# A Macaron block on one core: bias constants, abel terms and the causal mask handled differently

## What was changed

Bias constants: two casting copies at the start put them into DRAM in the operands' type; eight loads into `qT` and `kZ` are issued by ScalarE in the first expert pass, two more after it. Abel terms: they stand in SBUF beside the parts of `kZ` that hold no constants yet (layer 0) or any more (layer 1); the GELU of layer 0 is taken when the routing evacuates the term, its store to DRAM stays; in layer 1 the eight terms are loaded back at the start of the expert pass. The eight pair sums of layer 1 get buffers of their own, and their loads are issued one after the other. GpSimd also takes the pair sums of chunks 1 and 2 of layer 0 and 2 and 5 of layer 1. The mask of the second score pass is a product on TensorE, added to the scores before the exponential, and the selects on GpSimd are gone. GpSimd's roots are taken for four columns at a time where the other four are not wanted yet.

```diff
+POOL_SUMS = [(0, c) for c in range(1, CH)] + [(1, 2), (1, 5)]
+DVE_SUMS = [(0, 0)] + [(1, c) for c in range(CH) if (1, c) not in POOL_SUMS]
+EARLY_LOADS = 3
...
+        with nc.sbuf_tensor("kZ0", [P, NH, SEQ], FP32R) as kZ_0, nc.sbuf_tensor("kZ1", [P, NH, SEQ], FP32R) as kZ_1:
+            kZ = [kZ_0, kZ_1]
+        beside_kZ = [sb(f"beside_kZ{i}", [P, NH * SEQ]) for i in range(2)]
+        ab_all = [beside_kZ[1][:, (CH + c) * SEQ:(CH + c + 1) * SEQ].rearrange("p (t d) -> p t d", t=NT) for c in range(CH)]
+        last_sums = [beside_kZ[0][:, c * 2 * NT * ROW:(c + 1) * 2 * NT * ROW].rearrange("p (t k n) -> p t k n", t=NT, k=2)
+                     for c in range(CH - 1)] + [sums[0][:, :, :, :]]
...
 # SP
             def keep_abel(g):
                 wait(sp, abel_biased, g)
                 layer, c = divmod(g, CH)
+                if layer == 0:
+                    sp.dma_start(abel_act[SEQ * c:SEQ * (c + 1), :].rearrange("(t p) d -> p t d", p=P), ab_all[c]).then_inc(ab_stored, 16)
+                else:
+                    sp.dma_start(abel_in[SEQ * c:SEQ * (c + 1), :].rearrange("(t p) d -> p t d", p=P),
+                                 ab_in.rearrange("p (t d) -> p t d", t=NT)).then_inc(abel_kept, 16)
...
                     for t, start in enumerate(starts):
                         sp.dma_start(xg[q % X_BUFS][:, t, :],
                                      z_rows[layer][bass.ds(start, P), :]).then_inc(x_in[q % X_BUFS], 16)
-                    if q == X_BUFS - 1:
-                        load_abel(layer, 0)
-                        load_abel(layer, 1)
-                    if q >= X_BUFS + 4 and q % 2 == 0:
-                        store_abel(layer, (q - X_BUFS - 4) // 2)
+                    if layer and q == X_BUFS - 1:
+                        sp.wait_ge(abel_kept, 16 * (CH - 1))
+                        for c in range(EARLY_LOADS):
+                            load_abel(c, 0)
+                    if layer and q == X_BUFS:
+                        for c in range(EARLY_LOADS, CH - 1):
+                            load_abel(c, 1)
...
+            for c in range(CH):
+                load_sums(1, c)
+            for c in range(CH):
+                x_done(sp, 1, c)
+                sp.dma_start(ov[:, NT * c:NT * (c + 1), :], xs(c)).then_inc(stored, 16)
...
 # GpSimd
+            pool.dma_start(bias_q_r, bias_q_c).then_inc(bias_cast, 16)
+            pool.dma_start(bias_k_r, bias_k_c).then_inc(bias_cast, 16)
...
-            for u in range(2):
-                pool.dma_start(qT[u][:, :, :], bias_q_c).then_inc(bias_in, 16)
-                for q in range(NQ):
-                    pool.dma_start(kZ[u][:, NG * q:NG * q + NG, :],
-                                   bias_k_c[:, q:q + 1, :].to_broadcast([P, NG, SEQ])).then_inc(bias_in, 16)
...
-            def triangle(b, t, q):
-                wait(pool, exp_ok, b, UNITS * t + 5 * (q // 2 + 1))
...
             def batch(b, u, first, later):
-                triangle(b, 0, 0)
-                if b >= 2:
-                    send_z(CH + b - 2, (1,))
-                triangle(b, 0, 2)
...
 # ScalarE
             def abel_bias(g):
                 wait(act, routed, g, 1)
-                if g:
-                    wait(act, abel_kept, g - 1)
+                if g < CH:
+                    a_(ab_all[g].rearrange("p (b t) d -> p b t d", b=2), ps_al[:, :, :, 0:D], ACT.Gelu).then_inc(abel_biased.sem, 1)
+                    return
...
+                def load_bias(n):
+                    if n < 2:
+                        act.dma_start(qT[n][:, :, :].bitcast(FP32), bias_q_r.bitcast(FP32)).then_inc(bias_in, 16)
+                    else:
+                        u, q = divmod(n - 2, NQ)
+                        act.dma_start(kZ[u][:, NG * q:NG * q + NG, :].bitcast(FP32),
+                                      bias_k_r[:, q:q + 1, :].bitcast(FP32).to_broadcast([P, NG, SEQ])).then_inc(bias_in, 16)
...
-                    if p % 4 == 1 and p >= 5:
+                    if layer and p % 4 == 1 and p >= 5:
                         abel((p - 5) // 4)
+                    if layer == 0 and p % 4 == 2:
+                        if p == 2:
+                            act.wait_ge(bias_cast, 32)
+                        if p < 32:
+                            load_bias(p // 4)
                 h_out_(PAIRS - 1)
+                if layer == 0:
+                    wait(act, abel_added, 0)
+                    act.wait_ge(ab_stored, 16 * CH)
+                    load_bias(2 * NQ)
+                    load_bias(2 * NQ + 1)
...
 # TensorE, scores
                 if kind == "full":
-                    last = keys_rows(bank_[:, :], 0, head, True)
+                    keys_rows(bank_[:, :], 0, head, True)
                 elif kind == "mixed":
                     keys_rows(bank_[:, 0:P], 3, head, True)
-                    last = keys_rows(bank_[:, P:4 * P], 1, head, True)
+                    keys_rows(bank_[:, P:4 * P], 1, head, False)
                 else:
                     keys_rows(bank_[:, 0:2 * P], 2, head, True)
-                    last = keys_rows(bank_[:, 2 * P:4 * P], 2, head + NG, True)
-                last.then_inc(b_scores.sem, 1)
+                    keys_rows(bank_[:, 2 * P:4 * P], 2, head + NG, False)
+                masks(bank_, kind, mask_kq, (0, 0, 0)).then_inc(b_scores.sem, 1)
...
             def values(b, u, t, kb):
-                pe.wait_ge(exp_ok.sem, exp_ok.value(b, UNITS * (t + 1)))
-                pe.wait_ge(triangle_ok.sem, triangle_ok.value(b, MASK_OPS * t + 4 + (0, 1, 2, 1)[kb]))
                 if kb == 0:
+                    pe.wait_ge(exp_ok.sem, exp_ok.value(b, UNITS * (t + 1)))
```

More of the change, by code:

```diff
@@ L216, in macaron_block @@
         z1 = sb("z1", [P, CH, NT])
-        z2, thg, gate = (sb(n, [P, NT]) for n in ("z2", "thg", "gate"))
+        gate = sb("gate", [P, CH, NT])
+        z2 = thg = gate
         work = sb("work", [P, 3 * SEQ])
@@ L267, in macaron_block @@
         ys = [piece(NT, ROW) for _ in range(Y_BUFS)]
-        ab_pre = [piece(NT, D) for _ in range(2)]
-        ab = [piece(NT, D) for _ in range(2)]
+        skip = [piece(NT, D) for _ in range(2)]
         taken[0] = 0
@@ L301, in macaron_block, with terms @@
         qT = [sb(f"qT{i}", [P, NG, SEQ], FP32R) for i in range(2)]
-        kZ = [sb(f"kZ{i}", [P, NH, SEQ], FP32R) for i in range(2)]
+        with nc.sbuf_tensor("kZ0", [P, NH, SEQ], FP32R) as kZ_0, nc.sbuf_tensor("kZ1", [P, NH, SEQ], FP32R) as kZ_1:
[4 more added lines that the diff above has]
+                     for c in range(CH - 1)] + [sums[0][:, :, :, :]]
+        def terms(layer, c):
+            if layer == 0:
+                i = sums_turn(c)[0]
+                return sums[i], ab_c[i]
+            return last_sums[c], ab_all[c]
         vA = [sb(f"vA{i}", [P, NT, NH, HD + 1]) for i in range(2)]
@@ L403, in macaron_block @@
         ab_loaded = [sem(f"ab_loaded{i}") for i in range(2)]
-        ab_ok = Steps(sem("ab_ok"), CH)
-        ab_stored = [sem(f"ab_stored{i}") for i in range(2)]
+        ab_ok = Steps(sem("ab_ok"), 1)
+        ab_stored = sem("ab_stored")
+        bias_cast = sem("bias_cast")
         abel_added = Steps(sem("abel_added"), 10 * CH)
         sums_in = [sem(f"sums_in{i}") for i in range(3)]
+        last_sums_in = [sem(f"last_sums_in{c}") for c in range(CH)]
         summed = Steps(sem("summed"), 3)
@@ L464, in x_done, with operands @@
         def x_done(engine, layer, c):
-            if layer == 0 and c >= 3:
-                wait(engine, combined, c - 3)
+            if (layer, c) in POOL_SUMS:
+                wait(engine, combined, POOL_SUMS.index((layer, c)))
             else:
-                wait(engine, x_final, c if layer == 0 else 3 + c)
+                wait(engine, x_final, DVE_SUMS.index((layer, c)))
         def y_sent_up_to(engine, layer, q):
             engine.wait_ge(y_sent[q % Y_BUFS], 16 * NT * (layer * (QUADS // Y_BUFS) + q // Y_BUFS + 1))
-        def ab_stored_up_to(engine, layer, c):
-            engine.wait_ge(ab_stored[c % 2], 16 * (layer * (CH // 2) + c // 2 + 1))
         def sums_in_up_to(engine, layer, c):
-            i, n = sums_turn(layer, c)
-            engine.wait_ge(sums_in[i], 32 * n)
-            return i
+            if layer == 0:
+                i, n = sums_turn(c)
+                engine.wait_ge(sums_in[i], 32 * n)
+            else:
+                engine.wait_ge(last_sums_in[c], 16)
+        def operands(engine, b, u, h):
+            if early(b, 1):
+                engine.wait_ge(bias_in, 2 * 16 * (1 + NQ))
+                engine.wait_ge(att_cst, 1)
+            else:
+                wait(engine, b_scores, b - 2, UNITS * HALF * (h + 1))
+            wait(engine, qk_split, b)
+            groups = slice(HALF * h, HALF * (h + 1))
+            engine.dma_start(qT[u][ROW_MAX:ROW_MAX + 2 * NQ, groups, :].bitcast(FP32),
+                         zeros_max.bitcast(FP32).unsqueeze(1)
```

(77 more changed lines are left out.)

228 lines of the change are left out of this document (90 added, 138 removed).

## What the kernel has to compute

```python
x = x + 0.5 * ffn(layernorm(x), ...)
x = x + attn(layernorm(x), ...)      # 16 heads of 8, ALiBi bias, causal mask
x = x + 0.5 * ffn(layernorm(x), ...)

def ffn(x):
    xn = layernorm(x) * ln_gamma + ln_beta
    abel_out = gelu(xn @ abel_w + abel_b)
    w_dense = softmax over the top 2 of 8 logits xn @ moe_gate_w + moe_gate_b
    moe_out = sum_e w_dense_e * (gelu(xn @ ew1[e] + eb1[e]) @ ew2[e] + eb2[e])
    for i in range(3):
        moe_out = moe_out @ expm(gens[i])
    gate = sigmoid(concat(abel_out, moe_out) @ gc_w + gc_b)
    return x + abel_out * (1 - gate) + moe_out * gate
```

## The kernel as it stood

| | us | PE busy in it, us |
|---|---|---|
| median of 3 executions | 1058.13 (1057.09 to 1061.19) | |
| the profiled execution | 1046.67 | |
| its span | 1044.9 | 744.3 |
| to 176 us: loads, routing of layer 0 | 176 | 84.9 |
| 176 to 320: experts of layer 0 | 144 | 118.44 |
| 320 to 372: way into attention | 52 | 17.7 |
| 372 to 816: attention | 444 | 393.77 |
| 816 to 865: way into the experts of layer 1 | 49 | 14.35 |
| 865 to 1006: experts of layer 1 | 141 | 115.23 |
| 1006 to 1045: the closing sums | 39 | 0 |

### Its profile

How to read it: one execution, slowest core, us unless ns; L and a number is a source line. 1 busy time by engine, 2 the same in 40 slices (tenths; PEclk the granted TensorE clock), 3 DMA queues, 4 the chain that set the end, 5 groups by cost and what they waited for, 6 DMA issues and landing times.

```text
span 1044.9 us, 16910 instructions
## 1 busy us (share of the span) xinstructions
PE 744.3 (71%) x5087; PEld 539.3 (52%) x5087; DVE 529.2 (51%) x1860; ACT 401.2 (38%) x758; POOL 477.4 (46%) x574
## 2 busy tenths in 40 slices
PE   2437654979791388999898989998987517888820
PEld 1426553867671255565565646564644316767620
DVE  6445361233344497676676767675741230433446
ACT  3133101443340114656363645555555314433410
POOL 6645450455463105253746547363635432555530
PEclk9568775998895688999999989999998757998975
DMA  9931112333433212211313040303000223343338
GB/s 299 326 122 49 53 48 57 105 99 83 113 94 109 56 39 66 53 45 45 84 37 92 20 106 4 84 15 82 16 24 11 72 58 95 83 116 102 112 102 252
DMA packets 97665, 89.53 MB, mean 86 GB/s; under 512 B 12257, under 2 KB 80524, under 8 KB 97292
## 3 DMA queue, kind: packets, MB, share of 16 engines
q1 hardware_dynamic: 82208, 58.20, 21.4%
q0 software_dynamic: 13248, 28.89, 8.8%
q10 hardware_dynamic: 2124, 1.37, 0.6%
HBM read 45.89 MB, written 31.03 MB: 74 GB/s over the span
## 4 chain that ended last, share of the span: by engine, by line
PE 40%; DVE 16%; issue 11%; DMA 9%; POOL 7%; SPq 7%; ACT 6%; another core or an unknown queue 3%; DVEq 0%; POOLq 0%; ACTq 0%
PE bank L2058 6%; PE bank L2033 6%; PE bank L1986 5%; PE bank L1900 4%; PE bank L1873 4%; DMA arena<-abel_in 3%; DMA y_rows<-arena 2%; SPq L585 2%; ACT arena L1036 2%; PE bank L1885 2%; DVE mx L1560 2%; SPq L536 1%; PE pair L1820 1%; POOL y_rows L739 1%
## 5 line engine op out<-in xcount | busy, mean ns | idle before, releaser
L1036 ACT ACTIVATE arena<-bank 128x512 f32<-128x512 f32 x320 | 185.2, 600 | 175.4 <-PE bank L2033 153.2
L739 POOL DMA_INDIRECT y_rows<-arena x144 | 147.9, 1027 | 167.5 <-DVE arena L1472 137.6
L789 POOL TENSOR_SCALAR_AFFINE_SELECT arena<-arena 128x256 f32<-128x256 f32 (+1 forms) x192 | 89.6, 490 | 230.8 <-ACT arena L1036 228.4
L2033 PE MATMUL bank<-qT,kZ 128*128 128x512 f32 (+3 forms) x512 | 160.4, 385 | 19.2 <-ACT arena L1036 16.7
L1986 PE MATMUL bank<-kZ,qT 128*128 128x512 f32 (+3 forms) x512 | 150.2, 363 | 27.5 <-DMA kZ<-oT 15.9
L1472 DVE TENSOR_SCALAR arena<-bank,arena 128x132 f32<-128x132 f32 x144 | 44.5, 350 | 201.5 <-PE bank L1902 178.8
L1986 PEld LDWEIGHTS bank<-kZ,qT 128*128 128x128 f32 x512 | 90.6, 202 | 73.5 <-issue 26.8
L1560 DVE TENSOR_REDUCE mx<-bank 128x1 f32<-128x512 f32 x128 | 87.3, 682 | 49.6 <-PE bank L1960 43.6
L2033 PEld LDWEIGHTS bank<-qT,kZ 128*128 128x128 f32 x512 | 87.5, 203 | 43.0 <-ACT arena L1036 29.1
L1873 PE MATMUL bank<-w,arena 128*128 x288 | 94.4, 424 | 13.1 <-issue 12.7
L2058 PE MATMUL bank<-arena,vA 128*9 128x512 f32 (+3 forms) x1024 | 95.1, 451 | 11.6 <-issue 6.4
(11 more groups left out here) (264 smaller groups left out, 1372.6 us busy)
## 6 DMA issues: line engine op xcount, KB each, us to landing
arena<-z_rows SPq DMA_DIRECT2D x144, 66.0 KB
kZ<-in_bias_k POOLq DMA_DIRECT2D x8, 1024.0 KB
qT<-parts SPq DMA_DIRECT2D x42, 128.0 KB
kZ<-parts SPq DMA_DIRECT2D x168, 32.0 KB
sums<-y_rows SPq DMA_DIRECT2D x9, 528.0 KB
abel_in<-work SPq DMA_DIRECT2D x16, 256.0 KB
arena<-abel_in SPq DMA_DIRECT2D x16, 256.0 KB
abel_act<-arena SPq DMA_DIRECT2D x16, 256.0 KB
```

The lines of the kernel that those rows point to most:

```text
L739: g_.indirect_dma_start(y_rows[layer], bass.IndirectOffsetOnAxis(xg[q % X_BUFS][:, t, Z_PLACE:Z_PLACE + 1].bitcast(I32), 0), ys[q % Y_BUFS ...
L789: g_.affine_select(out=cut, in_=cut, compare_op=ALU.is_ge, fill=0.0, base=0, pattern=[[0, 2], [0, blocks], [1, P]], channel_multiplier=-1) ...
L1036: a_(dst, src, ACT.Exp).then_inc(exp_ok.sem, 1)
L2033: return mm(outp, kZ[u][:, h, lo:lo + P], qT[u][:, t, lo:SEQ], start=start, stop=True, skip_group_check=(kind != "full"))
```

## Timing with the edit

The kernel now needs 2.8% less time.

The kernel takes 1025.23 us (median of 10 executions, 1018.62 to 1034.03) where the one before takes 1055.29 us (1048.56 to 1062.25). The ratio is 0.972, with a 95% interval from 0.968 to 0.976: 30 us faster by the medians. One execution of each was profiled, with spans of 1026.4 and 1044.9 us. They differ by only 18.5 us, because the profiled execution of before, 1046.67 us, lies about 9 us under the median of its kernel, and that of the changed kernel, 1028.65 us, 3 us above.

The account below looks back on a forecast made before the run. It took TensorE to become the limit in the expert passes and counted it busy 394 of 444 us in attention. Its terms, -20 - 8 - 12 + 8 - 10 = -42, gave 1016 us, range 985 to 1043.

Parts of the forecast that it names:

- five terms: Whole kernel: start -20, first expert pass -8, second -12, attention +8, closing sums -10 us; sum -42.
- the expert passes: Both expert passes: without ScalarE's 23.5 and 21.6 us waits for abel loads TensorE becomes the limit; minus 8 and 12 us.
- attention: Attention: added mask products cost 30 us, late exponentials and GpSimd latency come back; net plus 8 us.
- the start: Before the first expert pass: moved bias loads and own term buffers remove ScalarE waits, squarings keep running; minus 20 us.
- the closing sums: Closing sums, 39 us: all eight loads leave at once and the abel terms are in place; minus 10 us.
- 4 us: First expert pass: 8 MB of bias loads now compete, so 8 us taken there against 12 in the second.
- The first wait: Start: ScalarE waits 13.9 us for a send of expert rows while ten 1 MB bias constants are queued on GpSimd's DMA.
- The second wait: Start: ScalarE waits 22.6 us in three places before evacuating the abel term, read as waiting for the previous term's store.
- 30 us of products: Attention: 40 more mask products per batch on TensorE, 3.8 us per batch, 30 us in all.
- 22 that come back: Attention: 16.7 us of waits on late exponentials and about 5 us of GpSimd latency at the end come back.
- late exponentials: Attention: 16.7 us of waits, fed by GpSimd's late pair sums through ScalarE's tanh, were to come back.

## Review

### Why the prediction was right, and where its terms were wrong

The forecast was 1016 us within 985 to 1043, made of five terms that sum to minus 42; 1025.2 us was measured, minus 30 by the medians. The terms for the expert passes and for attention hold. Those for the start and for the closing sums came to about half or less, and a stage without a term took 10 to 11 us back; that the total still lies well inside the range owes something to a wide range and to passes that gave a little more than was counted.

**The main cause: the abel terms no longer hold up the expert passes.** The forecast took 8 and 12 us for the two passes; they are 12 and 10 to 14 us shorter. Before, ScalarE waited 23.5 and 21.6 us there for abel loads that were issued two ahead, behind waits on SyncE, and TensorE waited for ScalarE's copies. With only the order of the loads of layer 1 put back, ScalarE's wait was again 18.9 us, that pass went from 132.8 and 128.9 us (two executions) to 141.3, and the kernel from 1025 and 1023 to 1036 us. For the pass of layer 0 the cause is argued from this, since no run put its loads back. The gain has two parts. TensorE's waits for ScalarE fell from 9.6 to 3.6 and 5.2 us in the first pass and from 9.4 to 2.8 and 5.1 in the second. And TensorE was busy 6 us less in the first and 3 to 5 us less in the second with the same 792 matmuls, at a mean granted clock of 0.94 to 0.96 in place of 0.90 and 0.92. The forecast, by which TensorE becomes the limit, had no term for the clock. How much of that part comes from the waits isn't shown: with the loads paced again, a window in which TensorE was busy 5.25 of 8 us was followed by one at 0.60, but three shorter waits were not, and a pass without any such wait was also granted 0.91 once and took 137.4 us. The 8 MB of bias loads that now run in the first pass, for which the forecast kept 4 us, cost nothing: with the loads moved back to the start, the pass took 132.6 us against 131.9 and 131.7.

**The start: one wait worth half its length, the other read wrongly.** The forecast took 20 us of two waits of ScalarE; the start got 7.5 to 9 us shorter. The first wait, 13.9 us for the write of a chunk's token rows behind the bias loads, is real: with eight of the loads put back at the start it returned as 14.5 us. That kernel's start was only 2.5 to 3.9 us longer, but it also left out a casting copy at the head and so had a lead of 3.8 to 3.9 us; from the second abel term, behind the copies, to the first expert rows it took 130.6 us, against 131.1 before and 122.7 and 124.3 in the changed kernel. So the loads cost 6.4 to 7.9 us, about half of the wait, and moving them is nearly all that the start gained. The second wait, 22.6 us before the abel term, was ascribed to the store of the term before, where the profile showed no releaser. With that store no longer waited for, ScalarE still waits 40.8 us at this place where it waited 48.1 in all (the 22.6, and 25.5 put down to VectorE's routing logits). Its longest piece is 14.7 us in every execution, before and after, and the one profile that names a releaser for it names those logits. This part of the 20 us gave next to nothing. At the head of the start two things without a term nearly cancel: with the casting copies VectorE waits for x until 19.55 us, where its second statistics began at 16.29 before, and GpSimd's roots for half of the columns take 4.18 us in place of 8.05.

**Attention: the forecast of a small loss holds.** It was 30 us of products against 22 that come back, plus 8 net. The products measured 28.7 and 24.8 us of TensorE in two executions, and TensorE's idle time in the stage fell from 53 to 32 and 33 us, so 20 to 21 came back. The stage grew by 2.4 to 5.4 us and the way behind it by 1.6 to 2.6; with the selects put back in the changed kernel, attention was 5 to 8 us shorter and the kernel took 1019 us, with an interval that overlaps that of the changed kernel. By its stages the mask part is a cost, hidden in the gain of the others. The size is right, but what came back is not what was named: of the 16.7 us on late exponentials, 15.2 remain, under two names. The waits on VectorE's maxima (8.0 us), on GpSimd's selects (3.1 us) and one of the V products without a releaser (6.4 us) are gone or nearly so, and TensorE is now busy 93% of the stage where it was 88%.

**The way into attention: the step that was missing.** The sum had no term for it, and it grew by 10 to 11 us: it took back about a third of what the expert passes and the start had given. Two of the ten bias loads go into the part of `kZ` that holds abel terms, so they can only be issued when the first pass ends, and there they meet the last expert results: 8.11 us from issue to landing where it was 2.46. With these two loads held until the first sums were in, the results landed in 2.30 us, but the engine that held them back, ScalarE, was then late by as much with the gate's tanh. The second piece, the two halves of the first operands issued by two engines at once, cost about 3 us: with both halves issued by SyncE, one after the other, the last piece of the first half landed in 2.32 us in place of 5.68, and the stage took 45.6 us in place of 48.0 and 49.0. "DMA: Bandwidth & Descriptors" of the Trainium skill says, under Queues, rings and completion order, that each DMA engine goes round the queues that have work, one packet at a time. By that rule transfers issued together from two queues hold each other up, and the traces agree for the piece that was waited for, with 5.68 us beside the other half and 2.32 without it. The third piece is VectorE beside GpSimd, which now takes sums there: four updates of x took 2.20 us where they had taken 1.15, and four normalisations 2.93 where they had taken 1.11.

**The closing sums: 10 us were forecast, 5.2 came.** The loads no longer set the stage, as forecast, but then VectorE does: after a first wait of 8.8 us it works without a break. Two sums given to GpSimd did not help, since VectorE's groups of four took 3.0 and 3.9 us beside them in place of 1.14; with all eight sums on VectorE every group took 1.14 to 1.27 and the stage 31.1 us in place of 33.4. "SBUF — State Buffer" of the Trainium skill states, under Who interferes with whom, that VectorE and GpSimd share a port pair, and that a VectorE instruction with two inputs in SBUF contends with a GpSimd instruction that reads SBUF. These groups have two such inputs, and the trace agrees: the group that fell into a pause of GpSimd took 1.14 us.

The stages of the profiled executions sum to 18.5 and, with the second execution of the changed kernel, 24.4 us. The rest of the 30 by the medians comes mostly from the profiled execution of before lying under its kernel's median, and isn't placed in a stage.

### What to carry to other kernels

A load that an engine in the middle of a pipeline needs should not be issued from a queue program that stands behind other waits: issued all at once into buffers of their own, loads of the same bytes made a pass of 141 us one of 129 to 133. When such buffers come from space that something else needs next, look at the moment the space is handed back: the loads that must follow then meet the busiest piece of the path. And a wait in the trace is worth only what the other engines don't fill: one of 14 us was worth 6 to 8, another of 15 us stood unchanged. Put a wait back alone to see its price, and look whether the edit shifted something else: here a copy that the edit left out hid half of the price, until the stretch behind it was read by itself.

### What the runs showed of the hardware

- 8 MB of background loads in a pass with a DMA share of 0.26 raised it to 0.48 and left the length of the pass as it was (132.6 us without, 131.7 and 131.9 with).
- With another transfer issued by ScalarE in the same microseconds, the last piece of one issued by SyncE landed in 5.68 us in place of 2.32; 2 MB of loads issued just ahead delayed a small scatter's landing from 2.3 to 8.1 us. 8 MB of loads queued ahead of such writes at the start made ScalarE wait 14.5 us for one of them, and cost 6.4 to 7.9 us.
- TensorE's granted clock differs between executions of the same expert code. The pass of layer 0 took 131.7 us at 0.94 in one kernel and 137.4 at 0.91 in another whose code up to the end of that pass is the same but for constants.
- GpSimd's tensor operations stretched VectorE's groups of four from 1.14 to up to 3.9 us. Moving two of eight sums to GpSimd made the eight slower by 2.3 us.
